# Two-layer field interaction: pairs inside a half put in another order, so that 14 instead of 16 slots of weights are read

### What does this kernel compute?

```python
def _cin_layer(x_prev, x0, W, b):
    return jnp.einsum('bik,bjk,hij->bhk', x_prev, x0, W) + b[None, :, None]

# e: (512, 26, 32), one row of 32 from each of 26 tables
x1 = _cin_layer(e, e, W1, b1)        # W1 (128, 26, 26)
x2 = _cin_layer(x1, e, W2, b2)       # W2 (128, 128, 26)
z = jnp.sum(jnp.concatenate([x1, x2], axis=1), axis=-1)          # (512, 256)
h = jnp.concatenate([z, dense_ctx], axis=1)                      # (512, 272)
h = jnp.maximum(h @ W_top1 + b_top1, 0.0)
h = jnp.maximum(h @ W_top2 + b_top2, 0.0)
y = h @ W_top3
```

### What was edited?

The 91 pairs of a half get a new order. The half is split into groups A (fields 0 to 3), B (4 to 8) and E (9 to 12). The 13 squares and the pairs inside a group stand in the first 32 rows, the pairs of A with B and of X (field 9) with the others in the next 29, the rest behind. Triples inside the half are read where those 61 rows lie: the first 32 rows of every own field are copied with one instruction into rows 96 to 127 of the other half's 13 slots, and the next 29 rows of the four E fields into one slot of their own. So a chunk has 14 slots. The weights are added up in place in w12t, in two turns, where before they were added up in own_w and copied by ScalarE. The multiplies follow the new order. Besides, the last spread of block 0 (fields 22 to 25) comes behind the copy of F's column 22 instead of behind its last column, and the first sums use the banks in an order that lets them start while F's last three columns are still copied. The programs that order W1's rows on the host follow the new order of pairs. The diff is cut to its core.

```diff
-SAME = HALF * (HALF + 1)
-FW = SAME + HALF * HALF + 1
+MIXED = 2 * NP
+FW = MIXED + HALF * HALF + 1
+A, B, E = range(0, 4), range(4, 9), range(9, HALF)
+X = E[0]
+OTHERS = range(0, X)
+IN_A = HALF
+IN_B = IN_A + tri(len(A) - 1)
+IN_E = IN_B + tri(len(B) - 1)
+FIRST = IN_E + tri(len(E) - 2)
+A_B = FIRST
+E_AB = A_B + len(A) * len(B)
+SECOND = E_AB + len(OTHERS)
+X_E = E_AB + len(E) * len(OTHERS)
+assert FIRST == ROWS_MAX and SECOND - FIRST <= ROWS_MAX and X_E + len(E) - 1 == NP
...
+def pairs_in_order():
+    inside = [(i, i) for i in range(HALF)]
+    for group in (A, B, E[1:]):
+        inside += [(group[i], group[j]) for j in range(1, len(group)) for i in range(j)]
+    return inside + [(i, j) for i in A for j in B] + [(e, i) for e in E for i in OTHERS] + [(X, e) for e in E[1:]]
...
-    OWN = [9, 11, 12]
-    N_OWN = len(OWN)
-    SHORT = 7
-    MOVES = [(7, 0, 32, N_OWN + 7, ALONE), (7, 32, tri(8), N_OWN + 8, ALONE),
-             (10, 0, 32, N_OWN + 9, ALONE), (10, 32, 64, N_OWN + 10, ALONE), (10, 64, tri(11), N_OWN + 11, ALONE),
-             (8, 0, tri(9), 0, 64)]
     PACKS = 5
-    MOVED = 16 * (1 + len(MOVES))
+    MOVED = 16 * 2
+    MOVED2 = 16 * (len(E) - 1)
     ASIDE = 16 * (QUARTERS + 1)
-    PER_CHUNK = N_OWN + HALF
+    PER_CHUNK = 1 + HALF
     N_SLOTS = NCH * PER_CHUNK
...
-        def short_to(c):
-            return T[c][ALONE:ALONE + tri(SHORT), HALF * (1 - c):HALF * (1 - c) + SHORT, :]
-
-        def short_from(c):
-            return T[c][0:tri(SHORT), HALF * c:HALF * c + SHORT, :]
-
-        def moved_to(c, move):
-            l, first, end, slot, row = move
-            return T[c][row:row + end - first, l_of(c, slot), :]
-
-        def moved_from(c, move):
-            l, first, end, slot, row = move
-            return T[c][first:end, HALF * c + l, :]
+        def first_to(c):
+            return T[c][ALONE:ALONE + FIRST, HALF * (1 - c):HALF * (2 - c), :]
+        def first_from(c):
+            return T[c][0:FIRST, HALF * c:HALF * (c + 1), :]
+        def second_to(c, k):
+            return T[c][ROWS * k:ROWS * k + SECOND - FIRST, HALF * c, :]
+        def second_from(c, k):
+            return T[c][FIRST:SECOND, HALF * c + E[k], :]
...
             sp.wait_ge(s_T, GROUPS)
-            sp.dma_start(short_to(0), short_from(0)).then_inc(s_moved, 16)
-            for move in MOVES:
-                sp.dma_start(moved_to(0, move), moved_from(0, move)).then_inc(s_moved, 16)
+            sp.dma_start(first_to(0), first_from(0)).then_inc(s_moved, 16)
+            for k in range(1, len(E)):
+                sp.dma_start(second_to(0, k), second_from(0, k)).then_inc(s_moved2, 16)
+            sp.wait_ge(s_moved, 16)
+            sp.dma_start(second_to(0, 0), second_from(0, 0)).then_inc(s_moved, 16)
...
-            spread(0, 4)
+                if c == NF - RING:
+                    spread(0, 4)
...
-                    if b == 0 and n == GROUPS + GROUPS // 2 - 1:
-                        place_own(1)
-
-            def place_own(c):
-                act.wait_ge(s_set, 2)
-                act.wait_ge(s_own, c + 1)
-                slots = slice(slot_of(c, N_OWN), slot_of(c, N_OWN + SHORT))
-                nc.scalar.copy(w12t[:, slots, ALONE:ALONE + tri(SHORT)], own_w[:, 0:SHORT, 0:tri(SHORT)])
-                for l, p0, p1, slot, row in MOVES:
-                    nc.scalar.copy(w12t[:, slot_of(c, slot), row:row + p1 - p0], own_w[:, l, p0:p1])
-                for s, l in enumerate(OWN):
-                    last = nc.scalar.copy(w12t[:, slot_of(c, s), 0:tri(l + 1)], own_w[:, l, 0:tri(l + 1)])
-                last.then_inc(s_placed, 1)
             def keep_z1(b):
                 act.wait_ge(s_z1_ps, b + 1)
...
-            def multiply(b, f):
-                c, j = divmod(f, HALF)
-                f0 = HALF * c
-                dve.wait_ge(s_turned, turned_by(b, f0, f + 1))
-                last = nc.vector.tensor_tensor(pairs[c][:, :, tri(j):tri(j + 1)], embT[b % 2][:, :, f0:f + 1],
-                                               embT[b % 2][:, :, f:f + 1].to_broadcast([P, ROWS, j + 1]), ALU.mult)
-                if j == HALF - 1:
-                    last.then_inc(s_pairs, 1)
+            def rows_at(c, row, n):
+                return pairs[c][:, :, row:row + n]
+            def emb_at(b, c, fields):
+                dve.wait_ge(s_turned, turned_by(b, HALF * c + fields[0], HALF * c + fields[-1] + 1))
+                return embT[b % 2][:, :, HALF * c + fields[0]:HALF * c + fields[-1] + 1]
+            def square(b, c):
+                fields = emb_at(b, c, range(HALF))
+                return nc.vector.tensor_tensor(rows_at(c, 0, HALF), fields, fields, ALU.mult)
+            def inside(b, c, group, row, j):
+                return nc.vector.tensor_tensor(rows_at(c, row + tri(j - 1), j), emb_at(b, c, group[0:j]),
+                                               emb_at(b, c, group[j:j + 1]).to_broadcast([P, ROWS, j]), ALU.mult)
+            def beside(b, c, f, group, row):
+                return nc.vector.tensor_tensor(rows_at(c, row, len(group)), emb_at(b, c, group),
+                                               emb_at(b, c, range(f, f + 1)).to_broadcast([P, ROWS, len(group)]),
+                                               ALU.mult)
+            def inside_a(b, c):
+                for j in range(1, len(A)):
+                    inside(b, c, A, IN_A, j)
+            def inside_b(b, c, first=1, end=len(B)):
+                for j in range(first, end):
+                    inside(b, c, B, IN_B, j)
+            def a_beside_b(b, c):
+                for i in A:
+                    beside(b, c, i, B, A_B + len(B) * i)
+                    if i % 2:
+                        breathe()
+            def e_beside_others(b, c, k):
+                beside(b, c, E[k], OTHERS, E_AB + len(OTHERS) * k)
+                breathe()
+            def inside_e(b, c):
+                beside(b, c, X, E[1:], X_E)
+                for j in range(1, len(E) - 1):
+                    last = inside(b, c, E[1:], IN_E, j)
+                last.then_inc(s_pairs, 1)
+            def rest(b, c):
+                square(b, c)
+                breathe()
+                a_beside_b(b, c)
+                for k in range(len(E)):
+                    e_beside_others(b, c, k)
+                inside_e(b, c)
...
-            def pack(b, c):
+            def pack_first(b, c):
                 dve.wait_ge(s_T, NG * b + GROUPS * (c + 1))
-                nc.vector.tensor_copy(short_to(c), short_from(c)).then_inc(s_packed, 1)
-                if c == 1 and b == 0:
+                nc.vector.tensor_copy(first_to(c), first_from(c)).then_inc(s_packed, 1)
+            def pack_second(b, c):
+                if c == 0:
+                    dve.wait_ge(s_packed, packed_by(b, 1))
+                elif b == 0:
                     dve.wait_ge(s_aside, ASIDE)
-                if c == 1 and b > 0:
-                    dve.wait_ge(s_packed, packed_by(b, 3))
-                for move in MOVES:
-                    last = nc.vector.tensor_copy(moved_to(c, move), moved_from(c, move))
+                    dve.wait_ge(s_packed, packed_by(b, 1))
+                else:
+                    dve.wait_ge(s_packed, packed_by(b, 4))
+                for k in range(len(E)):
+                    last = nc.vector.tensor_copy(second_to(c, k), second_from(c, k))
                 last.then_inc(s_packed, 1)
...
+            def join_own(c):
+                nA, nB, nE, nO, nL = len(A), len(B), len(E), len(OTHERS), len(LATER)
+                nc.vector.tensor_copy(own_at(c, 0, 0, (1, 0, HALF), (0, 1, FIRST)),
+                                      own_pair(c, 0, 0, (1, 0, HALF), (0, 1, FIRST)))
+                nc.vector.tensor_copy(second_at(c, 0, FIRST, (1, 0, nE), (0, 1, SECOND - FIRST)),
+                                      own_pair(c, X, FIRST, (1, 0, nE), (0, 1, SECOND - FIRST))).then_inc(s_fold, 1)
+                dve.wait_ge(s_fold, 2 * c + 1)
+                def plus(to, term):
+                    return add(to, to, term)
+                def one_turn(turn):
+                    for group, row in GROUPS_IN:
+                        for j in range(1, len(group)):
+                            at = row + tri(j - 1)
+                            if group is A:
+                                to = own_at(c, B[0], at, (1, 0, nB), (0, 1, j))
+                                if turn == 0:
+                                    plus(to, own_pair(c, A[j], A_B, (0, 1, nB), (0, nB, j)))
+                                else:
+                                    plus(to, own_pair(c, A[0], A_B + nB * j, (0, 1, nB), (1, 0, j)))
+                            else:
+                                to = own_at(c, A[0], at, (1, 0, nA), (0, 1, j))
+                                if turn == 0:
+                                    plus(to, own_pair(c, B[j], A_B, (0, nB, nA), (0, 1, j)))
+                                else:
```

(180 more changed lines are left out.)

135 lines of the change are left out of this document (71 added, 64 removed).

### Where does the old version spend its time?

One profiled execution on the slowest core, in us unless ns is written; L12 is line 12 of the kernel. 1 busy time (PEld: TensorE's weight loads), 2 busy tenths in 40 slices (PEclk: granted clock), 3 DMA queues, 4 the chain that ended last, 5 costly groups with the idle time before them and its releaser, 6 DMA issues.

```text
span 149.2 us, 3288 instructions
## 1 busy us (share of the span) xinstructions
PE 138.9 (93%) x1162; PEld 127.9 (86%) x1162; DVE 105.7 (71%) x550; ACT 99.7 (67%) x210; POOL 85.7 (57%) x93
## 2 busy tenths in 40 slices
PE   0999999985999799999999999999999999999994
PEld 0978787845999698998999999899999989999992
DVE  7578999999999999993099999009999900408000
ACT  7634998989468996757667865766795576660032
POOL 4777777787777777877777778777773000000000
PEclk9999999999699999999999999999999999999999
DMA  0999970011112111111100111011000000000000
GB/s 11 362 301 411 347 259 13 13 13 20 13 17 54 25 29 18 13 13 13 17 9 13 18 15 13 13 18 13 13 17 12 0 0 4 0 0 0 4 0 0
DMA packets 5484, 7.94 MB, mean 53 GB/s; under 512 B 2056, under 2 KB 3840, under 8 KB 5340
## 3 DMA queue, kind: packets, MB, share of 16 engines
q1 hardware_dynamic: 2716, 6.32, 12.5%
q0 software_dynamic: 2752, 1.41, 6.8%
HBM read 7.46 MB, written 0.00 MB: 50 GB/s over the span
## 4 chain that ended last, share of the span: by engine, by line
PE 86%; ACT 10%; DVE 2%; issue 1%
PE ring L801 32%; PE z_ps L819 20%; PE ring L791 11%; PE h_ps L868 6%; ACT diag L363 4%; PE z_ps L761 4%; PE z_ps L749 3%; PE z_ps L842 2%; PE h_ps L859 2%; PE h_ps L812 2%; PE h_ps L761 1%; ACT w L435 1%; PE z_ps L885 1%; PE z_ps L877 1%; ACT room_t L389 1%
## 5 line engine op out<-in xcount | busy, mean ns | idle before, releaser
L343 POOL DMA_INDIRECT emb<-in_tbl,idx x86 | 84.9, 988 | 27.2 <-issue 25.6
L801 PEld LDWEIGHTS ring<-diag,pairs 128*96 128x96 f32 (+1 forms) x512 | 50.3, 174 | 5.1 <-issue 3.7
L801 PE MATMUL ring<-diag,pairs 128*96 128x108 f32 (+1 forms) x512 | 51.6, 263 | 3.3 <-ACT diag L363 3.3
L556 DVE TENSOR_TENSOR pairs<-embT 128x32 f32<-128x32 f32 (+12 forms) x104 | 35.5, 381 | 13.1 <-PE ring L801 12.6
L389 ACT COPY room_t<-ring 96x432 f32<-96x432 f32 (+1 forms) x64 | 32.7, 517 | 16.5 <-PE ring L801 16.5
L363 ACT COPY diag<-embT 32x128 f32<-32x128 f32 (+4 forms) x56 | 33.7, 602 | 3.2 <-DVE embT L542 2.6
L819 PE MATMUL z_ps<-room_t,w 124*128 124x128 f32 (+7 forms) x256 | 30.4, 276 | 0.7 <-ACT w L435 0.7
L819 PEld LDWEIGHTS z_ps<-room_t,w 124*128 124x128 f32 (+7 forms) x256 | 29.2, 191 | 1.4 <-ACT w L435 0.9
L542 DVE STREAM_TRANSPOSE embT<-emb 128x32 f32<-128x32 f32 x104 | 17.4, 219 | 0.1
L791 PE MATMUL ring<-w1f,room_t 128*128 128x352 f32 x52 | 16.4, 466 | 0.0
L370 ACT COPY F<-ring 128x352 f32<-128x352 f32 x26 | 11.3, 455 | 5.9 <-PE ring L791 3.6
(11 more groups left out here) (72 smaller groups left out, 120.2 us busy)
## 6 DMA issues: line engine op xcount, KB each, us to landing
room_t<-in_w SPq DMA_DIRECT2D x6, 256.0 KB, 8.7
emb<-in_tbl,idx POOLq DMA_INDIRECT x86, 2.4
top<-in_top SPq DMA_DIRECT2D x1, 1026.5 KB, 12.4
w<-in_small SPq DMA_DIRECT2D x1, 896.0 KB, 5.9
w<-in_small SPq DMA_DIRECT2D x1, 640.0 KB, 8.7
wz_nat<-in_wz SPq DMA_DIRECT2D x1, 640.0 KB, 10.0
F<-in_next SPq DMA_DIRECT2D x1, 448.0 KB, 7.1
w_nat<-in_w SPq DMA_DIRECT2D x1, 352.0 KB, 3.1
```

The costliest lines, as they stand in the source:

```text
L343: nc.gpsimd.indirect_dma_start(emb[b % 2][:, f, :], None, tables[f], bass.IndirectOffsetOnAxis(ap=idx[:, b, f:f + 1], axis=0)).then_inc(s_ ...
L556: last = nc.vector.tensor_tensor(pairs[c][:, :, tri(j):tri(j + 1)], embT[b % 2][:, :, f0:f + 1], embT[b % 2][:, :, f:f + 1].to_broadcast([ ...
L801: last = nc.tensor.matmul(ring[n % RING][0:ROWS_OF[c], i * WIDE:(i + 1) * WIDE], pairs[c][:, r, :], diag[:, r, :, :], start=True, stop=True)
```

### How fast was the old version?

| what | value |
|---|---|
| time, median of 3 runs | 152.14 us (150.97 to 152.21) |
| the profiled execution: its time, its span | 151.12 us, 149.2 us |
| TensorE matmul busy | 138.9 us (93%), 1162 instructions |
| VectorE busy | 105.7 us (71%), 550 instructions |
| ScalarE busy | 99.7 us (67%), 210 instructions |
| GpSimd busy | 85.7 us (57%), 93 instructions |
| mean granted TensorE clock | 0.988 of full speed; the slice from 37.3 to 41.0 us shows 0.6 |
| chain that ended last | TensorE 86%, ScalarE 10%, VectorE 2% |
| first sums of the four blocks start at | 35.37, 68.08, 94.33 and 120.56 us |

### What was expected?

TensorE was taken to bound blocks 1 to 3, with VectorE close behind in block 0. Terms +4.6 - 2.0 slack - 0.7 - 2.8 + 1.0 clock + 0.2 late pack gave +0.3 us: 152.4 us, range 149.8 to 154.9.

### Faster or slower?

Change in run time: +3.1%.

The changed kernel took 156.31 us (median of 4 runs, 155.81 to 157.0), beside it the kernel before took 152.18 us: ratio 1.0307, 95% interval 1.026 to 1.0354. By this ratio it is about 4.7 us slower; the two medians lie 4.1 us apart. The forecast was 152.4 us and no change; the measured time lies above its range. The profiled executions have spans of 153.9 and 149.2 us, so the traces show the whole difference.

The account below looks back on a forecast made before the run.

Parts of the forecast that it names:

- the gains of block 0: Block 0: fewer slots save 0.47 us in its second chunk, fewer turned slots about 0.25; sooner spread closes most of 2.47.
- +0.6 for the multiplies: VectorE's multiplies go from 26 to 38 a block, estimated to add 0.6 us before chunk 1's weights.
- slack of about 2 us: Block 0, before the change: VectorE finished chunk 1's weights at 54.2, TensorE began turning them at 56.14; 2.0 us subtracted.
- +4.0 us for the four: VectorE's own and cross joins of chunks 0 and 1: +1.1 us per own, +0.9 per cross, from more instructions.
- On about as many elements: VectorE's joins: more instructions a chunk (own 37 to 48, cross 26 to 38) on a nearly unchanged element count.
- the clock's cost: Block 0: TensorE stands idle some 5 us, so a low clock may cost another 1 us.
- 2.8 us in blocks 1 to 3: TensorE saves four slots a block, 0.94 us each block, 2.8 us over blocks 1 to 3.
- packing keeps just ahead: Blocks 1 to 3: packing costs VectorE the same and stays just ahead; 0.2 us allowed for a late pack.
- 4.6: Block 0: VectorE's added joins and multiplies delay chunk 1's weights by 4.6 us, to about 58.8.

### Why was the prediction wrong?

**The main cause: in block 0 VectorE finishes chunk 1's weights 6.77 us later, and TensorE waits for them.** With 38 VectorE additions left out of chunk 1's joins, the changed kernel came back from 3.07% slower to 0.09% (ratio 1.0009, 0.9973 to 1.0045). With about 6.8 us of idle work put on VectorE in the kernel before, it became 3.3% slower (1.0268 to 1.0394). One run takes the loss away while keeping the slots, the other makes it while lacking them.

**The mechanism was right.** The prediction said that the gains of block 0 would end in front of a wait for VectorE, that TensorE would stand idle and its clock fall. The trace has the wait (61.04 us, after 2.37 us of idle time, behind another gap of 4.57 us), and putting the last spread back to its old place left the time where it was (ratio 1.0291, 1.02 to 1.0383, against 1.0307) although the sums then ended about 4 us later in its trace. What failed are the sizes of two terms.

**The first term that failed: "+0.6 for the multiplies", taken as all that VectorE loses before the joins.** The joins began 3.14 us later, at 34.48 instead of 31.34. Two things make that up. From the turn of field 15 to the joins, a stretch without waits for loads, VectorE needed 18.49 us (15.99 to 34.48) where the kernel before needed 16.88 in its own trace and 16.90 in the one with VectorE delayed: 1.6 us, not 0.6, is the price of the multiplies, cut into 38 instead of 26. Timelines show 320 elements started 0.41 us apart before, 160 elements 0.24 us apart now, so cutting one in two costs about 0.07 us, and twelve more instructions about 0.8 us (an estimate from these rows). Multiplies that directly follow the turn of their field start 0.33 us behind it, 0.26 before; why was not isolated.

The other 1.5 us stood already at the turn of field 15 (15.99 against 14.46 us): VectorE waited for the gathers of fields 13 and 14, 1.12 and 1.10 us, and did the masks of block 1 behind them, a moved line that the prediction did not speak of. But it need not be a price of the change: in the trace with VectorE delayed, the old code waited for the masks' load until 13.03 us and turned field 15 at 15.97, as late as the changed kernel. The joins of the changed kernel began at 34.12 to 34.93 us in five traces, and at 33.81 with the masks' line put back, whose time (ratio 1.0268, 1.0165 to 1.0371) cannot be told from the changed kernel's. So how much of the 1.5 us is the moved line and how much is when the loads came in one execution stays open. What did change is what such lateness costs: the kernel before could take it out of its slack of about 2 us, the changed kernel has none left.

**The joins were sized nearly right.** Predicted were +4.0 us for the four, measured +3.62 (1.09 + 1.15 + 0.87 + 0.51). In chunk 0's own part the 46 additions with their 7 one-element memsets take 4.39 us, 0.095 us for an addition of 14 elements on average. "On about as many elements" did not hold for this part, which works on 1183 elements a partition where it had 819. That such work is paid by the instruction is what the Trainium skill states (VectorE: DVE Perf Modes, the section on the TRN2 errata): a fixed extra latency per instruction, which one large tile pays once and many small tiles pay each. Its formula, 58 cycles plus the elements at 0.96 GHz, makes 75 ns of such an addition, an estimate from that page; the trace agrees in kind and has more, with the memsets in it.

**The size of the clock's cost came out right, in part by luck.** Predicted was 1.0 us, taken from block 0's sums, which took 13.92 us behind a gap of 2.47 us. With 36 f32 matmuls of no use in the two gaps, the granted clock stayed at 1.00, and the stretch from the first turned weights of chunk 1 to the next sums took 11.69 instead of 12.68 us: 1.0 us. The row that the price was taken from does not repeat, though: behind gaps of 2.47 and 2.42 us the same 128 sums took 12.27 us at the full clock in two other traces (VectorE delayed, spread put back). The overall ratio with the useless matmuls was 1.0239 (1.0154 to 1.0324), which overlaps the changed kernel's.

**The second term that failed: the saving of the slots, "2.8 us in blocks 1 to 3".** Blocks 1, 2 and 3 gained 0.27, -0.19 and 0.86 us, 0.94 in all. Only block 3 gained what the price of a slot says, in all traces of the changed kernel alike (27.78 to 27.83 us, before 28.64). In the others "packing keeps just ahead" did not hold: ScalarE waited 1.01 us for turned fields, spread them for 2.45 us and evicted z2 after it, so TensorE waited 0.64 and 0.51 us for z2, and 0.31 us for rows put aside. With the second pack of chunk 1 moved behind those turns, TensorE's wait for z2 vanished, and the two blocks took 25.69 and 26.08 us, 51.77 in all against 52.40 (the kernel: ratio 1.0203, 1.016 to 1.0247). Four more traces with the changed kernel's own blocks have 52.03 to 53.40 us, so only 0.26 us of that is clear of the spread. The lost gain is not made by block 0's lateness: the kernel before with its VectorE delayed kept 26.24 us in both blocks, and the changed kernel with the shorter joins spent 26.77 and 25.74 us. What holds the rest of the gain was not isolated.

So the forecast's sum of +0.3 us became +4.7: about 2.2 us more delay of VectorE (6.77 against 4.6, of it 1.0 for the multiplies and 1.5 for the late turn of field 15, less 0.4 that the joins came out cheaper), about 1.9 us less saved in the blocks, and small terms.

### What carries over to other kernels?

Fewer matmuls help only where TensorE is the last to be ready. When a change pays for them with more small instructions on another engine, compare when that engine's result is ready with when TensorE asks for it, stage by stage: here a slack of 2 us stood against 6.8 us of delay. Slack also absorbs the difference between executions: the same code reached the joins 1.5 us apart in two traces, a lateness that a slack of 2 us can hold and a slack of nothing cannot. Before you charge a late arrival to the change, look at it in several traces of each kernel. And in a steady state with several engines just ahead of each other, the price of a matmul says what leaving it out can bring, not what it will: 0.94 us a block was the price here, and 0.27, -0.19 and 0.86 us came.

### What did the runs show of the hardware?

- The granted clock fell after gaps of TensorE, and cost time only where no wait hid it: after 4.57 us of idle time 28 instructions of the weighing took 5.95 us (0.55 of full speed, close to the 1.2 GHz level), after 0.89 us 3.36 us in the run with the last spread put back.
- A gap of one length did not have one effect: behind 2.47 us of idle time the 128 sums took 13.92 us in one execution (mean granted clock 0.88) and 12.27 us in another (1.00), of the same code.
- Matmuls of no use, 4.18 us of them in each gap, kept the clock at 1.00 for the whole kernel, and were worth 1.0 us of the stretch behind; the span became 0.3 us shorter.
- VectorE's memset of 1152 f32 elements a partition shows 1.02 us, but the next began 1.21 us after its start: 1.05 ns an element is what it cost.
